# Late groups' squares in front of each tick's sums, and three banks for the first weighted sums

### What is the reference?

```python
x = x + attention(layernorm(x), wq, wk, wv, wo)   # 8192 x 4096; 32 query heads of 128, one shared key/value head, causal
x = x + ffn(layernorm(x), W_base, b_base, W_router, lora_A, lora_B)  # base matmul + top-2 of 8 rank-16 adapters
```

### What does the change do?

VectorE's loop over the ticks calls `late_part` (squares, variance, scaled mean, keys and values of the late groups) at the head of a tick, in front of the normalisation and the sums of that tick, where it stood behind them. The weighted sums of entries 0 to 6 go round three PSUM banks: the two of before and `kvb`, which the late groups use. Their first batch waits for the bank's last reader three entries back, and the first statistics of a late group wait until seven entries are normalised. From entry 7 on there are two banks again. Nothing that is computed changes.

```diff
-        ppv = vps
         den = bank[2][:]
         kvb = bank[3][:]
+
+        def ppv(e):
+
+            return (vps + [kvb])[e % 3] if e <= 6 else vps[e % 2]
...
                         if part == 0:
                             t.wait_ge(a_vt, g)
+                            t.wait_ge(d_raw, 7)
                         stat_part(g, part, xl[jq % 6])
...
-                    if b == FIRST_BATCH[e] and e >= 2:
-                        t.wait_ge(d_raw, e - 1)
+                    if b == FIRST_BATCH[e] and e >= 3:
+                        t.wait_ge(d_raw, e - 2 if e <= 6 else e - 1)
...
-                        ins = t.matmul(ppv[e % 2], value_tile(j), u_t(b, 1, i),
+                        ins = t.matmul(ppv(e), value_tile(j), u_t(b, 1, i),
                                        start=(j == 0), stop=(j == e))
...
-                                    ppv[e % 2].rearrange("p (h r) -> p h r", h=32),
+                                    ppv(e).rearrange("p (h r) -> p h r", h=32),
...
                 for b in range(INV_TICK[-1][1] + 1):
+                    if b < NBATCH:
+                        late_part(b)
                     while normalised < NENT and INV_TICK[normalised][0] <= b:
...
                         add_group(groups_done)
                         groups_done += 1
-                    if b < NBATCH:
-                        late_part(b)
```

### Where does the old version spend its time?

The page is one execution under the profiler, slowest core; times in us unless marked ns, Lnnn a source line. Parts: engine busy times, 40 slices in busy tenths (PEclk is TensorE's granted clock), DMA queues, the critical chain, the costliest instruction groups (busy, mean ns, idle before and its releaser), DMA issues.

```text
span 2936.3 us, 42283 instructions; the slowest of 8 cores (2925.6 to 2936.3 us)
## 1 busy us (share of the span) xinstructions
PE 2758.7 (94%) x13448; PEld 1195.2 (41%) x13716; DVE 1325.8 (45%) x2218; ACT 1296.9 (44%) x1330; POOL 126.0 (4%) x244
## 2 busy tenths in 40 slices
PE   3999999998898999999999999999999998999999
PEld 3444444443343433333343434334444454544444
DVE  6221111214877777776767676661221133312111
ACT  6101010103788988888888989990000021100000
POOL 0000000000000000000000001001001000011000
PEclk9999999999999999999999999999999999999999
DMA  9977777756130303030312101509877869478832
GB/s 264 143 115 111 108 113 117 112 85 106 25 58 1 58 1 58 1 58 1 58 19 40 30 1 26 91 1 177 176 160 140 162 175 217 134 144 183 175 97 72
DMA packets 77028, 280.07 MB, mean 95 GB/s; under 512 B 8720, under 2 KB 9104, under 8 KB 62864
## 3 DMA queue, kind: packets, MB, share of 16 engines
q0 software_dynamic: 33616, 176.24, 37.8%
q1 hardware_dynamic: 38592, 84.33, 10.1%
q10 hardware_dynamic: 4608, 16.78, 2.0%
HBM read 417.89 MB, written 33.55 MB: 154 GB/s over the span
## 4 chain that ended last, share of the span: by engine, by line
PE 68%; ACT 11%; DVE 8%; DMA 6%; issue 5%; ACTq 0%; DVEq 0%; SPq 0%; another core or an unknown queue 0%
PE big L585 25%; PE big L421 15%; ACT uring L681 10%; PE big L500 9%; PE bank L514 7%; DMA xres<-xown 4%; PE big L397 2%; PE bank L399 2%; PE bank L360 2%; DVE tsum L859 2%; DVE tsum L863 2%; PE bank L469 1%; PE bank L479 1%; DMA qr<-xown 1%; DVE kwork L785 1%
## 5 line engine op out<-in xcount | busy, mean ns | idle before, releaser
L681 ACT ACTIVATE uring<-big,shift 128x1024 bf16<-128x1024 f32 (+1 forms) x1056 | 1114.3, 1099 | 153.7 <-PE big L500 114.4
L500 PE MATMUL big<-qr,KV 128*128 128x512 bf16 x2037 | 623.3, 380 | 42.0 <-ACT uring L681 31.4
L585 PE MATMUL big<-xnT,qr 128*128 128x512 bf16 x2754 | 613.6, 380 | 6.7 <-DVE xsum L1010 3.3
L514 PE MATMUL bank<-uring,KV 128*128 128x512 bf16 x2030 | 611.3, 379 | 7.9 <-DVE qr L906 5.2
L421 PE MATMUL big<-xnT,wq 128*128 128x512 bf16 x1988 | 450.2, 381 | 14.6 <-DVE xnT L778 6.5
L585 PEld LDWEIGHTS big<-xnT,qr 128*128 128x128 bf16 x2816 | 275.0, 98 | 333.0 <-issue 6.6
L1010 DVE TENSOR_TENSOR xsum<-big,xres 128x512 f32<-128x512 f32 x128 | 88.5, 692 | 545.0 <-DMA xres<-xown 230.3
L859 DVE TENSOR_TENSOR tsum<-uring 128x1024 bf16<-128x1024 bf16 x341 | 234.9, 689 | 217.6 <-ACT uring L681 215.2
L500 PEld LDWEIGHTS big<-qr,KV 128*128 128x128 bf16 x2080 | 172.2, 97 | 387.3 <-issue 291.2
L514 PEld LDWEIGHTS bank<-uring,KV 128*128 128x128 bf16 x2080 | 202.1, 97 | 255.6 <-issue 12.6
L421 PEld LDWEIGHTS big<-xnT,wq 128*128 128x128 bf16 x2048 | 197.4, 98 | 256.8 <-issue 30.9
(11 more groups left out here) (122 smaller groups left out, 1644.8 us busy)
## 6 DMA issues: line engine op xcount, KB each, us to landing
wq<-wqh POOLq DMA_DIRECT2D x32, 1024.0 KB, 10.0
xnT<-xt POOLq DMA_DIRECT2D x32, 1024.0 KB, 9.5
xnT<-woh POOLq DMA_DIRECT2D x48, 512.0 KB, 24.4
xnT<-wbh POOLq DMA_DIRECT2D x40, 512.0 KB, 26.1
qr<-xown SPq DMA_DIRECT2D x8, 2048.0 KB, 21.7
qr<-xt POOLq DMA_DIRECT2D x16, 1024.0 KB, 11.7
xe<-xt POOLq DMA_DIRECT2D x16, 1024.0 KB, 11.7
xres<-xown SPq DMA_DIRECT2D x64, 256.0 KB, 10.3
```

The source lines that it names most:

```text
L500: ins = t.matmul(to, key_tile(j), qr[:, 4096 + e * 512:4096 + (e + 1) * 512], start=True, stop=not masks)
L514: ins = t.matmul(ppv[e % 2], value_tile(j), u_t(b, 1, i), start=(j == 0), stop=(j == e))
L585: ins = t.matmul(yps[n % NB], raw3[:, tt, c * 128:(c + 1) * 128], ws[s % 3][:, c * 512:(c + 1) * 512], start=(c == 0), stop=(c == 31 and s ...
L681: s.activation(u_t(b, len(tiles)), big[b % 2][:, 0:n], AF.Exp, bias=shift[:], scale=SCALE).then_inc(a_exp, 1)
```

### How fast was the old version?

| | before |
|---|---|
| median of 3 runs | 2939.33 us (2934.13 to 3294.15) |
| profiled execution, its own time | 2937.9 us |
| span of its slowest core | 2936.3 us (cores 2925.6 to 2936.3) |
| TensorE busy | 2758.7 us (94%) |
| VectorE busy | 1325.8 us (45%) |
| ScalarE busy | 1296.9 us (44%) |
| mean granted TensorE clock | 0.990 to 0.998 |

### What happened to the run time?

Change in run time: -0.77%.

The changed kernel takes 2916.44 us, the median of 6 runs; the kernel before, timed beside it in 6 runs as well, takes 2940.85 us. The ratio is 0.9923, 95% interval [0.9908, 0.9937]: about 22.6 us less (0.0077 x 2940.85). In some runs the cores of a die show a lower mean clock and the time is some per cent longer; the medians include such runs and the ratios leave them out. The prediction had said 2926 us, in a range of 2912 to 2942 us.

The account below looks back on a forecast made before the run. It took the attention stage to be bound by TensorE, busy well over nine tenths, with ScalarE's exponentials close behind. Terms: 2939 - 16 - 2 + 4 = 2925 us; forecast 2926 us, 2912 to 2942 in 8 of 10 cases.

Parts of the forecast that it names:

- The main cause: Attention stage behind 760 us: TensorE waits for VectorE's late-group squares, 21.4 us in 16 pieces, set by VectorE's order.
- The term that was too small: Squares in front: three quarters of the 21.4 us wait gained, 16 us; the rest returns as waits for ScalarE.
- The cost in the first late group: First late group: sums come later by a square, 1.22 us, delaying denominators; four such pieces cost about 4 us.
- The rival of 2955 us: Full VectorE: delayed sums hold up denominators and exponentials at each of 64 squares, about 0.5 us apiece; no separate chance.
- the other two terms: Third bank for the first entries, 2 us gained; later sums in the first late group, about 4 us lost.
- The third bank: First entries: removes waits for VectorE's normalised write, 2.9 us in four pieces, perhaps as much earlier; counted 2 us.

### Why was the prediction right, and where its sum was off?

**The main cause was the one named.** TensorE stood still for VectorE's squares of the late groups, because VectorE runs in program order and had a group of sums or a normalisation of the same tick in front of them. With the squares alone put in front, the kernel took 2923.03 us (ratio 0.9941 [0.9926, 0.9956]); TensorE's wait of 20.4 us for them between 850 and 1960 us (core 7) was gone, and as a mean of the eight cores the exponentials gained 19.7 us in late groups 9 to 15, ticks 136 to 842 (group 8 is the first late one). Of the whole gain of 22.8 us in the attention stage, 17.4 us are the squares, net of 2.3 us that they cost in the first late group. The squares themselves are as long as before: one took 1.22 us in both. The Trainium skill (VectorE: DVE Perf Modes, "The perf-mode tier table") gives 1224 ns for a product of two bf16 tiles of 2048 elements in SBUF, and the trace agrees: the change moved this work and did not shorten it.

**The term that was too small: what the waits cost.** The prediction took three quarters of the wait of 21.4 us, 16 us, as gained and thought the rest would return as waits for ScalarE. The share that returned was about right. With the squares alone in front, 21.7 us of waits were gone on core 7 (20.4 us for the squares, 1.3 us of the scores behind their sums), and 5.7 us were new: 2.9 us for ScalarE and, not foreseen, 2.3 us of denominators for their sums and 0.5 us without a named cause. That leaves 16.0 us. Yet these ticks became 21.8 us shorter on core 7, and 19.7 us as a mean of the cores.

What the prediction had no term for is TensorE's clock. In the kernel before, core 1 waited 2.23 us for squares, started again at 888.66 us, and from 889.7 to 893.1 us its granted clock was 0.50, the lower of the two levels (1.2 GHz). A matmul is drawn 0.38 us long at full clock, though matmuls that wait for nothing start 0.22 us apart (in the kernel after a denominator at 915.55 us, the next score at 915.77 us). The Trainium skill (TensorE: Matmul & The Clock Gate, "Step-by-step: what each phase is for") describes this overlap, the drain of one matmul under the next, and gives 216 ns from one to the next at 512 columns; the 0.22 us here agree. In that stretch of core 1 they start 0.43 us apart (890.48 and 890.91 us). Cores 1, 4 and 7 had three such half-clock stretches in ticks 136 to 842, all eight cores 12, cores 3 and 5 none; each began within 1.1 us of the end of a wait of 1.8 to 2.2 us for squares. These ticks took 865.6 to 865.8 us on the cores with three, 861.4 us on those with none, and 863.6 us as a mean. With the squares in front no core has any, and the ticks take 843.8 to 844.0 us. So of the 19.7 us about 2.1 us are lost clock, and 17.6 us were gained on a core that had kept its clock. There TensorE's idle time fell by 16.3 us; the 1.2 us between stand in no row of waits and stay open, and so does why the clock fell on some cores and not on others behind the same wait.

That a wait of TensorE was a loss at all was read rightly: ScalarE, two buffers of scores behind it, starved with it. With the squares alone in front, ScalarE's idle time ahead of the exponentials fell on core 7 from 156.6 to 136.9 us over the whole stage, by 19.7 us, and the stage became 19.4 us shorter there.

**The term that was missing: keys and values.** Variance, mean, keys and values moved with the squares, and the prediction gave them no term. Moved alone, they made ticks 58 to 136 2.5 us shorter on every core (97.3 to 94.8 us), and ticks 136 to 842 1.2 us shorter on the cores at full clock (from 861.4 us to between 860.1 and 860.3 us), 3.7 us in all. The whole change gains the same on top of the squares alone (97.3 to 94.8 us and 843.9 to 842.7 us). The mean of that kernel's stage is 4.3 us shorter, because it had 9 half-clock stretches in these ticks and the kernel before 12; its time, 2937.34 us, cannot resolve so little (ratio 1.0014 [0.9980, 1.0047]). What they remove stands in the list of waits: 1.2 us for the keys' statistics and 1.0 us for the values from 850 to 1960 us, small rows under the large one.

**The cost in the first late group was there, but half as large.** The prediction counted 4 us, because VectorE is nearly full in those ticks (busy for 43.1 of the 50 us from 731 to 781 us on core 7 before) and later sums hold up the denominators. With the whole change ticks 24 to 58 took 50.5 us, and with the whole change but the old order in that group 48.7 us, so the order costs 1.8 us. The sums did come later: one denominator's wait was 2.41 us instead of 1.55 us on core 7. But TensorE's idle time in these ticks is 9.5 us in both kernels, as a mean of the cores; the loss goes with the clock, which was 0.50 for 3.4 to 6.8 us of these ticks on every core with the whole change, and 0.50 nowhere in them with the old order. The rival of 2955 us, such a loss at each of the 64 squares (2939 - 16 + 32, without the other two terms), did not come: in groups 9 to 15 the denominators' waits rose by 2.3 us in all. Their sums are used five ticks later there, and only three in the first 18 ticks of the first group's squares; that this is the reason was not tried.

**The third bank gave 1 us, not 2.** Alone, it put the exponentials ahead by 2.6 us in the first 8 ticks; at tick 58 1.2 us were left, and behind it cores at full clock took as long as before (861.5 and 861.4 us for ticks 136 to 842). Between 685 and 795 us TensorE's wait for the bank fell from 6.5 to 0.4 us on core 7, and the denominators' waits behind it rose from 10.5 to 16.7 us.

So the sum was -16 - 2 + 4 = -14 us for squares, bank and first group, where the traces show -19.7 - 1.2 + 1.8 and -3.7 us for keys and values, -22.8 us. The direction, the range and the main cause held. Squares and first group were priced too cautiously, the bank too highly, and keys and values and the clock had no price; the range held although the sum missed by 9 us.

### What carries over to other kernels?

When one engine's short job is what another waits for, and the engine runs in order, put that job in front of work with slack; read from the timeline what stood ahead of it, and from the engine that is fed next whether it starved too. If it did, most of the wait is gain: here 17.6 us of about 21.8 us on a core at full clock. Then look at TensorE's granted clock behind the long waits: what it loses there stands in no row of waits, and it came back with the waits' end. Go through the small rows of the wait view as well for everything that the edit moves, and do not pay for a buffer where the engine that empties it is what TensorE waits for: here the wait turned up one instruction later.

### What did the runs show that was not expected?

The cores became alike, and the clock tells why. From the first to the last exponential they took 1283.1 to 1288.0 us before, 1268.1 to 1268.4 us with the squares alone in front, and 1262.1 to 1263.3 us with the whole change; with the third bank alone they still spread from 1282.4 to 1286.8 us. Ticks 136 to 842, by core, with the number of stretches at half clock that begin in them (worked out from the traces):

```
core                              0      1      2      3      4      5      6      7
before, us                    863.3  865.8  862.4  861.4  865.6  861.4  862.9  865.6
  half-clock stretches            1      3      1      0      3      0      1      3
third bank alone, us          864.8  861.6  864.8  861.5  862.6  865.9  863.2  864.9
  half-clock stretches            2      0      2      0      1      3      1      2
keys and values alone, us     860.1  860.2  862.4  862.7  862.8  861.7  862.7  860.3
  half-clock stretches            0      0      2      2      2      1      2      0
squares alone, us             843.8  843.8  843.9  843.8  843.8  844.0  843.9  843.8
  half-clock stretches            0      0      0      0      0      0      0      0
```

The kernels that keep the squares behind the sums have such stretches, now on one core and now on another; with the squares in front there are none. The whole change, with and without the old order in the first late group, has none in these ticks either (842.6 to 842.9 us on every core). The waits for the squares thus cost TensorE clock beside idle time, and the spread of the cores in these ticks goes with it: without such a stretch they take 861.4 us before, with three 865.6 to 865.8 us. What decides on which core the clock falls was not tried.

The gain of each late group's squares was the same to 0.1 us with the squares alone and with the whole change (4.8 us in ticks 136 to 170, 3.5 us in 248 to 282, as means of the cores). The totals of the three parts add up to the whole within 0.1 us, but this is closer than they can be expected to: each is a mean over cores that differ by up to 5 us before, and in the first late group their sum is 0.7 to 0.8 us off, at ticks 58 and 136.
